# Dividing the first weight transfers between SyncE and GpSimd in an eight-batch LoRA feed-forward kernel

## The chip, the cores and the metric

The kernel runs on one core of one Trainium2 chip. The metric is the device time of one execution in microseconds; each kernel is executed several times and the median of the runs is compared. A profiled execution of the kernel before gives the trace that is read here.

## The reference, cut to what matters

Eight batches of 128 tokens with 512 features. In the first layer each batch is multiplied with the weight of its own adapter, picked from 16 by an index that is an input (`itok_B_0_15`); the result goes through a scaled dense weight and is added to x. In the second layer a dense weight with a small picked LoRA pair is followed by a base weight and eight experts whose mixture a softmax sets.

```python
x = x + L0_ffn(L0_cond(x, itok_B_0_15, L0_cond_weight), L0_ffn_weight, scale, bias)
x = x + L1_ffn(L1_cond(x, L1_cond_weight, bias, lora_A, lora_B, itok_B_0_4), W_org, down, up, keys, Wq)

# L0_cond: each batch has the weight of its adapter
w = weight[adapter_ids]
return jnp.einsum('bsi,boi->bso', x, w)

# L0_ffn: a weight scaled by blocks of 128 x 128
out = jnp.einsum('bsi,oi->bso', x, w_deq) + bias
```

## The kernel before, in words

Everything is fp32. Most products are made in three passes of a split into a high and a low part, for which ScalarE rounds the high part (`_hi`) and VectorE subtracts it to get the low one (`_lo`); the first three batches of the first layer (`DIRECT = 3`) skip the split and multiply the fp32 chunks as they come, a chunk taking TensorE four pass instructions (line 706).

All weights stream through eight staging buffers of 128 x 1024 fp32, 512 KB each (`staged`, `STAGES = 8`). The list `stream` (lines 74 to 78) gives the order of the chunks, two to a 512 x 512 weight: number 0 and 1 are the adapter of batch 0, 2 and 3 of batch 1, 4 and 6 of batch 2, 5 and 7 are the two halves of the dense weight `wd`, 8 and 9 the adapter of batch 3, and so on through all adapters, `w1`, `worg`, `down` and `up`. Chunk n lies in buffer n mod 8.

SyncE issues all of them from one queue, in that order (lines 229 to 262). It first reads all eight adapter indices into registers (line 244); then it walks the stream, and from chunk 8 on it waits until the chunk that held the buffer before has been consumed (`wait_consumed`, line 233: `a_done` for a direct chunk, which counts TensorE's finished chunks of the first layer, `wd_lo` for `wd`). Ahead of a batch's first chunk it also issues the batch's tokens, 256 KB (`load_x`, line 242; batch 0's come from ScalarE's queue, line 291). Each buffer has a semaphore `stage_in`, which a landed chunk raises by 16.

```python
            adapters = nc.values_load_multi_w_load_instructions(
                adapter_ids[0:1, 0:B], engines=[mybir.EngineType.SP], min_val=0, max_val=N_ADAPT - 1)[1]
            for n, (kind, b, c) in enumerate(stream):
                if n >= STAGES:
                    wait_consumed(stream[n - STAGES])
```

TensorE starts with 11 products of zeros (`WARM_UP`, line 873), then does the chunks of batch 0 (`stage_a`, lines 691 to 714), and for each later batch the first chunk, the transposes of the batch before (`turn_y`, line 724), and the second chunk. After batch 2 comes the first half of the dense stage (`stage_f0_first`, line 754): one part that needs the first half of `wd`, the transposes of batch 2, and a second part that needs the second half (`wd_lo` at 4).

A half of `wd` is scaled in place by VectorE (`scale_wd`, line 484, two instructions a half), rounded by ScalarE (`split_wd`, line 322) and split by VectorE (line 490, through line 469). Both engines work through hand-written lists (lines 401 to 463 and 601 to 670), in which these steps stand behind the splits of the batches' results (`split_y`).

GpSimd builds the identity for the transposes and some constants (lines 267 to 273), waits until three batches have been copied out (`y_copied`, line 275), and then reads the LoRA labels one by one and issues the LoRA transfers (lines 276 to 286). Its transfers run on a queue of their own, which the profile calls software_dynamic (q0); SyncE's queue is hardware_dynamic q1.

Of the kernel before, what the change touches and what calls it, by code (L numbers as in the profile page):

```python
# [43 lines left out]
def adaln_ffn_program(nc, xT, adapter_ids, labels, w0, wd, wd_scale, bias0, w1, bias1,  # L44
                      lora_a, lora_bT, worg, down, up, keysT, wqT, out):
    B, _, KT, S = xT.shape
    N_ADAPT, _, WCOLS = w0.shape
# [15 lines left out]
    CHUNKS = KT // CK  # L63
    CCOLS = CK * FEAT
    STAGES = 8
    WARM_UP = 11
    W0_SLOTS = 4
    DIRECT = 3
# [5 lines left out]
    stream = chunks_of(*(("w0", b) for b in range(DIRECT - 1)))  # L74
# [2 lines left out]
    stream += chunks_of(*(("w0", b) for b in range(DIRECT, B - 1)), ("w1", 0), ("w0", B - 1))  # L77
    stream += chunks_of(("worg", 0), ("down", 0), ("up", 0))
    chunk_no = {key: n for n, key in enumerate(stream)}

    def is_direct(key):
        return key[0] == "w0" and key[1] < DIRECT
# [23 lines left out]
    with ExitStack() as ctx:  # L106
# [3 lines left out]
        def sem(name):  # L110
            return ctx.enter_context(nc.semaphore(name))
# [5 lines left out]
        staged = [sb(f"staged{i}", [P, CCOLS]) for i in range(STAGES)]  # L117
# [54 lines left out]
        coeff_ps = misc_bank[:, 32:32 + KT * B].rearrange("p (t b) -> p t b", b=B)  # L172

        stage_in = [sem(f"stage_in{i}") for i in range(STAGES)]
        x_in = [sem(f"x_in{b}") for b in range(B)]
        lora_a_in = [sem(f"lora_a_in{b}") for b in range(B)]
        small_in = {n: sem(f"{n}_in") for n in ("scale", "bias0", "bias1", "wq", "keys")}
# [24 lines left out]
        up_done, out_ready = sem("up_done"), sem("out_ready")  # L202

        block = ctx.enter_context(nc.Block())

        def f32(ap):
            return ap.bitcast(F32)
# [21 lines left out]
        @block.sync  # L229
        def _(sp):  # L230
            sources = {"wd": wd, "w1": w1, "worg": worg, "down": down, "up": up}

            def wait_consumed(key):
                if is_direct(key):
                    sp.wait_ge(a_done, CHUNKS * key[1] + key[2] + 1)
                elif key[0] == "wd":
                    sp.wait_ge(wd_lo, CK * (key[2] + 1))
                else:
                    sp.wait_ge(w_lo, splits_to[key])

            def load_x(b):
                sp.dma_start(x1[:, b, :, :], xT[b]).then_inc(x_in[b], 16)

            adapters = nc.values_load_multi_w_load_instructions(  # L244
                adapter_ids[0:1, 0:B], engines=[mybir.EngineType.SP], min_val=0, max_val=N_ADAPT - 1)[1]
            for n, (kind, b, c) in enumerate(stream):
                if n >= STAGES:
                    wait_consumed(stream[n - STAGES])
                if kind == "w0":
                    if b >= 1 and c == 0:  # L250
                        load_x(b)
                    src = w0[bass.ds(adapters[b], 1)].rearrange("a p n -> (a p) n")
                else:
                    src = sources[kind]
                sp.dma_start(staged[n % STAGES][:, :], src[:, c * CCOLS:(c + 1) * CCOLS])\  # L255
                  .then_inc(stage_in[n % STAGES], 16)
            for h in range(HALVES):
                for n, (m, _, b0, b1) in enumerate(out_tiles[h], tiles_before[h]):
                    sp.wait_ge(out_ready, n + 1)
                    sp.dma_start(out[h, m, :, b0:b1, :], half_x1(h, m)[:, b0:b1, :]).then_inc(out_stored[n], 16)  # L260
            for stored in out_stored:
                sp.wait_ge(stored, 16)


        @block.gpsimd
        def _(pool):
            nc.gpsimd.memset(ident[:, :], 0.0).then_inc(ident_zero, 1)
            pool.wait_ge(ident_zero, 1)
            nc.gpsimd.affine_select(out=ident[:, :], in_=ident[:, :], compare_op=ALU.not_equal, fill=1.0,
                                    base=0, pattern=[[-1, P]], channel_multiplier=1).then_inc(ident_ready, 1)  # L270
            for q in range(EPT):
                for r in range(EPT):
                    nc.gpsimd.memset(expert_rows[:, q, r * RE:(r + 1) * RE], float(q == r)).then_inc(expert_rows_ready, 1)

            pool.wait_ge(y_copied, DIRECT)
            for h in range(HALVES):
                for b in range(HB * h, HB * (h + 1)):
                    label = pool.value_load(labels[0:1, b:b + 1], min_val=0, max_val=N_LABEL - 1)
                    pool.dma_start(lora_a_sb[:, b, :, :],
                                   lora_a[bass.ds(label, 1)].rearrange("a p k r -> (a p) k r"))\  # L280
                        .then_inc(lora_a_in[b], 16)
                if h == 0:
                    for g in range(HB):
                        pool.dma_start(lora_b_sb[slot(g), :], lora_bT).then_inc(lora_b_in[g], 16)
            pool.dma_start(wq_sb[:, :, :], wqT).then_inc(small_in["wq"], 16)
            pool.dma_start(keys_sb[:, :], keysT).then_inc(small_in["keys"], 16)
# [3 lines left out]
        def _(act):  # L290
# [10 lines left out]

            def split_weight(kind, b, c):
                n = chunk_no[kind, b, c]
                act.wait_ge(stage_in[n % STAGES], 16 * (n // STAGES + 1))
                src = staged[n % STAGES][:, :].rearrange("p (k n) -> p k n", k=CK)
                if kind == "w0":
                    j = CHUNKS * b + c
                    if j >= CHUNKS * DIRECT + W0_SLOTS:
                        act.wait_ge(a_done, j - W0_SLOTS + 1)
                    nc.scalar.activation(w0_pair[j % W0_SLOTS][0][:, :, :], src, ACT.Copy).then_inc(w_hi, 1)  # L310
                    return
                if kind == "up":
                    act.wait_ge(group_done, group_no["F", 1, KT - 1] + 1)
                if kind in ("down", "worg"):
                    act.wait_ge(a_done, CHUNKS * B)
                hi = resident[kind][0]
                nc.scalar.activation(hi[:, c * CK:(c + 1) * CK, :], src, ACT.Copy).then_inc(w_hi, 1)  # L317
# [149 lines left out]
        def _(dve):  # L467
# [8 lines left out]
            def scale_wd(k):  # L476

                n = chunk_no["wd", 0, k // CK]
                if k == 0:
                    dve.wait_ge(small_in["scale"], 16)  # L480
                if k % CK == 0:
                    dve.wait_ge(stage_in[n % STAGES], 16 * (n // STAGES + 1))
                blocks = staged[n % STAGES][:, k % CK * FEAT:(k % CK + 1) * FEAT].rearrange("p (m n) -> p m n", m=KT)
                nc.vector.tensor_tensor(blocks, blocks, scale_sb[:, :, k:k + 1].to_broadcast([P, KT, P]), ALU.mult)\
                    .then_inc(wd_scaled, 1)
# [188 lines left out]
        def _(pe):  # L674
# [16 lines left out]
            def stage_a(b, c, meanwhile=None):  # L691

                n, j = chunk_no["w0", b, c], CHUNKS * b + c
# [2 lines left out]
                    pe.wait_ge(y_copied, b - 1)  # L696
                if direct:
                    pe.wait_ge(x_in[b], 16)
                    pe.wait_ge(stage_in[n % STAGES], 16 * (n // STAGES + 1))
                else:  # L700
                    pe.wait_ge(x_lo, b - DIRECT + 1)
                    pe.wait_ge(w_lo, splits_to["w0", b, c])
# [244 lines left out]
```

## Time and profile before

| What | us |
|---|---|
| median of 3 runs | 162.86 |
| lowest and highest run | 162.01, 163.42 |
| the profiled execution, its own time | 162.98 |
| its span, from the first to the last instruction | 161.3 |

The profile is read in times from the span's start. Engines are PE (TensorE), PEld (its weight loads), DVE (VectorE), ACT (ScalarE), POOL (GpSimd) and SP (SyncE); a name with a q (SPq, POOLq) is the engine's instruction queue, where register work and the issue of transfers stand. L255 is line 255 of the kernel before. PEclk is the clock that TensorE was granted, as a share of its full speed. The names `w` and `wd` in `staged<-w` and `staged<-wd` are the adapter weights (and `w1`) and the dense weight.

### The profile page before, as it was taken

What the parts mean: (1) busy time and instruction counts of PE and PEld (TensorE: products, weight loads), DVE (VectorE), ACT (ScalarE), POOL (GpSimd) and SP (SyncE); (2) the same over time, 40 slices, a digit from 0 to 9 for tenths busy, and PEclk for the clock granted to TensorE, in tenths of its full rate; (3) what the DMA queues carried; (4) which work ended last, traced back from release to release, by engine and by line L of the source; (5) the groups of instructions that cost most, each with busy time, mean ns of one, the idle gap of its engine ahead of it and who ended that gap; (6) DMA issues with size and microseconds to landing.
All of it is one profiled execution on the core that took longest, in us unless ns stands there. A gap on an engine that the chain in (4) does not pass through costs nothing.

```text
span 161.3 us, 2101 instructions
## 1 busy us (share of the span) xinstructions
PE 152.5 (95%) x780; PEld 126.2 (78%) x780; DVE 77.0 (48%) x137; ACT 58.2 (36%) x111; POOL 8.5 (5%) x24
## 2 busy tenths in 40 slices
PE   7349999999999999999999999999999999999993
PEld 7324459879988888998888888878888888889892
DVE  0000388959999796656690246425525413000231
ACT  3000359669687933712650531107343200000000
POOL 2000000216123000000000000000000000000000
PEclk9956999999999999999999999999999999999999
DMA  2299999999985500000000000000000024200224
GB/s 68 58 330 356 415 404 405 407 393 397 284 302 145 217 0 0 4 0 0 0 0 0 4 0 0 0 0 0 4 0 0 0 74 121 65 4 0 65 65 130
DMA packets 10074, 19.03 MB, mean 118 GB/s; under 512 B 1360, under 2 KB 5456, under 8 KB 10064
## 3 DMA queue, kind: packets, MB, share of 16 engines
q1 hardware_dynamic: 8992, 17.57, 30.8%
q0 software_dynamic: 496, 1.05, 2.0%
q10 hardware_dynamic: 576, 0.27, 0.6%
q8 instruction: 6, 0.10, 0.2%
q14 instruction: 4, 0.03, 0.1%
HBM read 16.79 MB, written 2.10 MB: 117 GB/s over the span
## 4 chain that ended last, share of the span: by engine, by line
PE 92%; SPq 3%; DMA 2%; issue 1%; DVE 0%
PE bank L678 26%; PE bank L679 26%; PE bank L680 26%; PE bank L706 8%; SPq L244 3%; DMA staged<-w 2%; PE bank L794 2%; PE bank L724 2%; PE bank L810 1%; PE bank L849 0%; PE bank L862 0%; DVE x L598 0%; PE bank L855 0%; SPq L255 0%
## 5 line engine op out<-in xcount | busy, mean ns | idle before, releaser
L678 PE MATMUL bank<-y_hi,wd_hi 128*128 128x256 f32 (+1 forms) x60 | 17.9, 298 | 0.0
L598 DVE TENSOR_TENSOR x<-bank,x 128x512 f32<-128x512 f32 (+1 forms) x9 | 5.7, 632 | 25.4 <-PE bank L680 25.4
L706 PE MATMUL bank<-staged,x 128*128 128x512 f32 x24 | 13.1, 698 | 4.7 <-DMA staged<-w 4.7
L679 PE MATMUL bank<-y_lo,wd_hi 128*128 128x256 f32 (+1 forms) x60 | 17.4, 290 | 0.0
L680 PE MATMUL bank<-y_hi,wd_lo 128*128 128x256 f32 (+1 forms) x60 | 17.4, 290 | 0.0
L469 DVE TENSOR_TENSOR y_lo<-bank,y_hi 128x512 fp32r<-128x512 f32 x8 | 5.5, 686 | 18.7 <-ACT y_hi L336 18.7
L706 PEld LDWEIGHTS bank<-staged,x 128*128 128x128 f32 x24 | 5.2, 228 | 10.6 <-issue 10.6
L679 PE MATMUL bank<-x1s_lo,w_hi 128*128 128x512 f32 x32 | 12.5, 390 | 0.0
L678 PE MATMUL bank<-x1s_hi,w_hi 128*128 128x512 f32 x32 | 12.5, 390 | 0.0
L680 PE MATMUL bank<-x1s_hi,w_lo 128*128 128x512 f32 x32 | 12.5, 389 | 0.0
L678 PEld LDWEIGHTS bank<-y_hi,wd_hi 128*128 128x128 f32 x60 | 11.4, 190 | 1.1 <-DVE y_lo L469 1.0
L679 PEld LDWEIGHTS bank<-y_lo,wd_hi 128*128 128x128 f32 x60 | 11.4, 191 | 0.2
L680 PEld LDWEIGHTS bank<-y_hi,wd_lo 128*128 128x128 f32 x60 | 11.4, 191 | 0.2
L329 ACT ACTIVATE y_tok<-bank 128x512 f32<-128x512 f32 x8 | 4.8, 596 | 17.8 <-PE bank L706 14.4
L469 DVE TENSOR_TENSOR worg_lo<-staged,worg_hi 128x1024 fp32r<-128x1024 f32 x8 | 9.7, 1224 | 2.2 <-ACT worg_hi L317 1.3
L344 ACT ACTIVATE x1s_hi<-x 128x512 fp32r<-128x512 f32 x8 | 5.0, 630 | 9.8 <-DVE x L515 9.8
L589 DVE SCALAR_TENSOR_TENSOR c_lo<-bank,coeffs,c_hi 128x128 fp32r<-128x128 f32 x16 | 4.5, 344 | 6.4 <-ACT c_hi L397 6.4
L469 DVE TENSOR_TENSOR down_lo<-staged,down_hi 128x1024 fp32r<-128x1024 f32 x6 | 7.1, 1219 | 0.3 <-ACT down_hi L317 0.3
L680 PEld LDWEIGHTS bank<-x1s_hi,w_lo 128*128 128x128 f32 x32 | 6.0, 188 | 1.3
L679 PEld LDWEIGHTS bank<-x1s_lo,w_hi 128*128 128x128 f32 x32 | 6.0, 188 | 1.2
L679 PE MATMUL bank<-c_lo,wd_hi 128*128 128x512 f32 (+1 forms) x20 | 6.9, 347 | 0.0
L678 PE MATMUL bank<-c_hi,wd_hi 128*128 128x512 f32 (+1 forms) x20 | 6.9, 347 | 0.0
(116 smaller groups left out, 349.4 us busy)
## 6 DMA issues: line engine op xcount, KB each, us to landing
staged<-w SPq DMA_DIRECT2D x18, 512.0 KB, 8.2
x<-xT SPq DMA_DIRECT2D x7, 256.0 KB, 7.4
out<-x SPq DMA_DIRECT2D x7, 256.0 KB, 2.6
staged<-wd SPq DMA_DIRECT2D x2, 512.0 KB, 9.9
staged<-worg SPq DMA_DIRECT2D x2, 512.0 KB, 7.2
staged<-down SPq DMA_DIRECT2D x2, 512.0 KB, 7.0
staged<-up SPq DMA_DIRECT2D x2, 512.0 KB, 4.6
lora_a_sb<-lora_a POOLq DMA_DIRECT2D x8, 64.0 KB, 4.9
```

What stands on the lines that cost most here:

```text
L244: adapters = nc.values_load_multi_w_load_instructions(adapter_ids[0:1, 0:B], engines=[mybir.EngineType.SP], min_val=0, max_val=N_ADAPT - 1)[1]
L329: nc.scalar.activation(y_tok[b % 2][:, :], y_bank[b % 2][:, :], ACT.Copy).then_inc(y_copied, 1)
L344: nc.scalar.activation(by_batch(x1_pair[0][:, m, :]), half_x1(h, m), ACT.Copy).then_inc(f_hi, 1)
L469: return nc.vector.tensor_tensor(out_lo, value, f32(hi), ALU.subtract)
L589: last = nc.vector.scalar_tensor_tensor(h_of[h][1][:, t, cols], bank[group_bank[g]][:, cols], coeffs[:, t, HB * h + b:HB * h + b + 1], f32 ...
L598: nc.vector.tensor_tensor(x1_tile, by_batch(bank[at][:, :])[:, b0:b1, :], x1_tile, ALU.add)\
L678: nc.tensor.matmul(acc, s_hi, m_hi, start=first, stop=False)
L679: nc.tensor.matmul(acc, s_hi, m_lo, start=False, stop=False)
L680: return nc.tensor.matmul(acc, s_lo, m_hi, start=False, stop=last)
L706: last = nc.tensor.matmul(y_bank[b % 2][:, :], x1[:, b, k, :], staged[n % STAGES][:, kk * FEAT:(kk + 1) * FEAT], start=k == 0, stop=k == K ...
L724: last = nc.tensor.transpose(t_bank[:, k * P:(k + 1) * P], y_tok[b % 2][:, k * P:(k + 1) * P], ident[:, :])
L794: last = nc.tensor.matmul(misc_bank[:, cols], a_tile, part[:, k, cols], start=k == 0 and part is x1_pair[0], stop=k == KT - 1 and part is ...
```

## The change

SyncE reads only batch 0's index ahead of its first transfer, issues the two chunks of batch 0 and the tokens of batches 1 and 2, and then reads the five indices of batches 3 to 7. GpSimd reads the indices of batches 1 and 2 as its first work, and after its constants it waits until chunk 0 has landed and issues chunks 2 to 7. These six get semaphores of their own, `early_in`, and the helper `landed` gives the one to wait for, with the count that a later filling of the same buffer needs on `stage_in`. From chunk 8 on all is SyncE's as before, but a batch's tokens are issued ahead of the wait for the buffer instead of behind it.

```diff
         stage_in = [sem(f"stage_in{i}") for i in range(STAGES)]
+        early_in = [sem(f"early_in{i}") for i in range(STAGES - CHUNKS)]
...
+        def landed(n):
+
+            if CHUNKS <= n < STAGES:
+                return early_in[n - CHUNKS], 16
+            fills = n // STAGES + (n % STAGES < CHUNKS)
+            return stage_in[n % STAGES], 16 * fills
...
-            adapters = nc.values_load_multi_w_load_instructions(
-                adapter_ids[0:1, 0:B], engines=[mybir.EngineType.SP], min_val=0, max_val=N_ADAPT - 1)[1]
-            for n, (kind, b, c) in enumerate(stream):
-                if n >= STAGES:
-                    wait_consumed(stream[n - STAGES])
-                if kind == "w0":
-                    if b >= 1 and c == 0:
-                        load_x(b)
-                    src = w0[bass.ds(adapters[b], 1)].rearrange("a p n -> (a p) n")
-                else:
-                    src = sources[kind]
+            def load_chunk(n, adapter=None):
+                kind, b, c = stream[n]
+                src = sources[kind] if kind != "w0" else w0[bass.ds(adapter, 1)].rearrange("a p n -> (a p) n")
                 sp.dma_start(staged[n % STAGES][:, :], src[:, c * CCOLS:(c + 1) * CCOLS])\
                   .then_inc(stage_in[n % STAGES], 16)
+
+            first = sp.value_load(adapter_ids[0:1, 0:1], min_val=0, max_val=N_ADAPT - 1)
+            for n in range(CHUNKS):
+                load_chunk(n, first)
+            for b in range(1, DIRECT):
+                load_x(b)
+            later = nc.values_load_multi_w_load_instructions(
+                adapter_ids[0:1, DIRECT:B], engines=[mybir.EngineType.SP], min_val=0, max_val=N_ADAPT - 1)[1]
+            for n in range(STAGES, len(stream)):
+                kind, b, c = stream[n]
+                if kind == "w0" and c == 0:
+                    load_x(b)
+                wait_consumed(stream[n - STAGES])
+                load_chunk(n, later[b - DIRECT] if kind == "w0" else None)
...
         @block.gpsimd
         def _(pool):
+            early = nc.values_load_multi_w_load_instructions(
+                adapter_ids[0:1, 1:DIRECT], engines=[mybir.EngineType.Pool], min_val=0, max_val=N_ADAPT - 1)[1]
...
+            pool.wait_ge(stage_in[0], 16)
+            for n in range(CHUNKS, STAGES):
+                kind, b, c = stream[n]
+                src = wd if kind == "wd" else w0[bass.ds(early[b - 1], 1)].rearrange("a p n -> (a p) n")
+                pool.dma_start(staged[n][:, :], src[:, c * CCOLS:(c + 1) * CCOLS]).then_inc(early_in[n - CHUNKS], 16)
...
-                act.wait_ge(stage_in[n % STAGES], 16 * (n // STAGES + 1))
+                act.wait_ge(*landed(n))
```

VectorE's wait in `scale_wd` (line 482) and TensorE's in `stage_a` (line 699) change in the same way as ScalarE's.

On SyncE, at the start of the program, this stood before; `staged0` to `staged7` are the eight buffers, `x1` the tokens, and ISA rows are the register instructions of a read or of an address:

```order
L244 TENSOR_LOAD adapter_ids_ptr
L244 TENSOR_LOAD adapter_ids
L244 ISA x16
L255 ISA
L255 DMA staged0<-w0 128x1024
L255 ISA
L255 DMA staged1<-w0 128x1024
L242 DMA x1<-xT 128x512
L255 ISA
L255 DMA staged2<-w0 128x1024
```

Now, on the same engine at the same place (the lines are those of the changed kernel), the list is read in two pieces:

```order
L259 TENSOR_LOAD adapter_ids_ptr
L259 TENSOR_LOAD adapter_ids
L259 ISA x2
L256 ISA
L256 DMA staged0<-w0 128x1024
L256 ISA
L256 DMA staged1<-w0 128x1024
L251 DMA x1<-xT 128x512 x2
L264 TENSOR_LOAD adapter_ids_ptr
L264 REGISTER_ALU
L264 TENSOR_LOAD adapter_ids
L264 ISA x10
```

The 16 register instructions ahead of the first transfer have become 2, buffers 2 to 7 are gone from the queue, both token transfers follow the two chunks, and 10 register instructions stand behind them.

On GpSimd, between its constants and its LoRA transfers, nothing stood between these two rows before:

```order
L273 MEMSET expert_rows 8x64 x4
L278 TENSOR_LOAD labels_ptr [waits y_copied]
```

Now the wait for chunk 0 and the six chunks stand there:

```order
L290 MEMSET expert_rows 8x64 x4
L296 ISA [waits stage_in0]
L296 DMA staged2<-w0 128x1024
L296 ISA
L296 DMA staged3<-w0 128x1024
L296 ISA
L296 DMA staged4<-w0 128x1024
L296 DMA staged5<-wd 128x1024
L296 ISA
L296 DMA staged6<-w0 128x1024
L296 DMA staged7<-wd 128x1024
L301 TENSOR_LOAD labels_ptr [waits y_copied]
```

The six transfers have moved from SyncE's queue to GpSimd's in the same order among themselves, behind one wait.

## Rows read from the trace of the kernel before

**Rows 1.** The page, first part: busy us, share of the span, instructions.
```profile
PE 152.5 (95%) x780; PEld 126.2 (78%) x780; DVE 77.0 (48%) x137; ACT 58.2 (36%) x111; POOL 8.5 (5%) x24
```

**Rows 2.** Chain that ended last, 0 to 12 us: start us, us, what.
```profile
0.88 0.85 SPq L244
...
1.75 2.00 SPq L244
...
3.79 0.17 SPq L244
...
5.61 0.15 SPq L244
...
6.03 4.02 DMA staged<-w
```

**Rows 3.** Transfers issued at 6.03, 10.34, 10.74 and 14.49: KB, us to landing.
```profile
staged<-w SPq DMA_DIRECT2D x1, 512.0 KB, 4.0
...
staged<-w SPq DMA_DIRECT2D x1, 512.0 KB, 9.7
...
staged<-wd SPq DMA_DIRECT2D x1, 512.0 KB, 10.6
...
staged<-w SPq DMA_DIRECT2D x1, 512.0 KB, 8.8
```

**Rows 4.** Windows: length, busy by engine, then PEclk, DMA share, GB/s.
```profile
7.00:7.50 0.50, 0.00 (x0) 0.00 (x0) 0.00 (x0) 0.00 (x0) 0.00 (x0) 1.00 0.36 115
7.00:9.20 2.20, 0.00 (x0) 0.00 (x0) 0.00 (x0) 0.00 (x0) 0.00 (x0) 0.70 0.85 236
14.50:15.00 0.50, 0.50 (x2) 0.26 (x1) 0.00 (x0) 0.00 (x0) 0.00 (x0) 0.78 1.00 397
16.00:18.00 2.00, 2.00 (x9) 0.99 (x8) 0.00 (x0) 0.60 (x1) 0.00 (x0) 1.00 1.04 426
```

**Rows 5.** The same chain, 10 to 27 us: TensorE's chunks and transposes.
```profile
10.19 7.63 PE bank L706 x12
...
18.26 3.44 PE bank L706 x8
...
22.13 1.72 PE bank L706 x4
...
26.72 0.44 PE bank L724 x4
```

**Rows 6.** Timeline: start us, us, engine, line, out<-in; warm-up, and VectorE on wd1.
```profile
1.21 4.27 PE L873 MATMUL bank<-zeros 128*128 128x128 f32 x22 [1.21 <-DVE zeros L601]
...
23.41 1.28 DVE L484 TENSOR_TENSOR staged<-staged,scale_sb 128x512 f32<-128x512 f32 x2
...
25.04 1.29 DVE L469 TENSOR_TENSOR wd_lo<-staged,wd_hi 128x512 fp32r<-128x512 f32 x2 [0.35 <-ACT wd_hi L322]
```

**Rows 7.** Line 279, GpSimd's LoRA transfers: ns min/median/max, first and last start us.
```profile
L279 POOLq MOVE lora_a_sb<-lora_a x8: 29/29/29, 27.5 to 49.9; - x8
L279 POOL DMA_DIRECT2D lora_a_sb<-lora_a x8: 534/537/674, 28.2 to 50.4; - x8
...
DMA to landing us min/median/max: 2.1/4.9/5.8
```

**Rows 8.** DMA queues from 28.2 to 32.0: packets, MB, share of 16 engines.
```profile
q1 hardware_dynamic: 490, 1.52, 101.4%
q8 instruction: 1, 0.02, 1.7%
```

**Rows 9.** DMA queues from 32.0 to 32.5.
```profile
q1 hardware_dynamic: 40, 0.14, 71.9%
q0 software_dynamic: 22, 0.06, 32.7%
```

**Rows 10.** DMA queues from 41.5 to 42.5.
```profile
q1 hardware_dynamic: 36, 0.13, 58.5%
q0 software_dynamic: 47, 0.09, 44.3%
```

**Rows 11.** DMA queues from 49.0 to 49.2, after GpSimd's issue at 47.88.
```profile
q0 software_dynamic: 8, 0.03, 59.2%
```

More of the change, by code:

```diff
@@ L79, in adaln_ffn_program @@
     chunk_no = {key: n for n, key in enumerate(stream)}
+    assert DIRECT * CHUNKS + CHUNKS == STAGES
     def is_direct(key):
@@ L481, in scale_wd @@
                 if k % CK == 0:
-                    dve.wait_ge(stage_in[n % STAGES], 16 * (n // STAGES + 1))
+                    dve.wait_ge(*landed(n))
                 blocks = staged[n % STAGES][:, k % CK * FEAT:(k % CK + 1) * FEAT].rearrange("p (m n) -> p m n", m=KT)
@@ L698, in stage_a @@
                     pe.wait_ge(x_in[b], 16)
-                    pe.wait_ge(stage_in[n % STAGES], 16 * (n // STAGES + 1))
+                    pe.wait_ge(*landed(n))
                 else:
```

## The prediction, made before the changed kernel ran

> **What bounds the kernel now.** I read the page first. TensorE is busy for 152.5 us, 95% of the span [rows 1], so nearly every microsecond by which its dense work starts later or earlier goes through to the end, and the only large hole to look at is the front. Second, the chain of waits over the first 12 us [rows 2]: SyncE reads the adapter list (two loads of 0.85 and 2.00 us, then eight pairs of register instructions), issues the first transfer at 6.03, and TensorE's first real matmul starts at 10.19. The whole start is one chain: read, issue, 4.0 us until the chunk has landed [rows 3], matmul. I call the chunks of 512 KB by their order in the stream: c0, c1 (batch 0), c2, c3 (batch 1), c4, wd0, c5, wd1, then c8, c9 (batch 3), c10 and so on; x1, x2, x3 are the 256 KB token loads.
>
> Third, the windows [rows 4]: once the first bytes move the DMA engines are full, at 397 to 426 GB/s in the two late windows, so at 0.41 MB per us a chunk (0.524 MB) costs 1.28 us, and what lands when is a question of order. The granted clock is 1.00 until 7.5 and 0.70 in the mean from 7.0 to 9.2, so it falls to its lower level (1.2 GHz) at about 7.9, some 2.4 us after the warm-up matmuls end at 5.48 [rows 6]; 0.78 in the window from 14.5 puts its return to 2.4 GHz at about 14.7, 4.5 us after the first real matmul. Fourth, the chain over the front and TensorE's and VectorE's rows [rows 5, 6]: a chunk is four passes of 0.43 us at the full clock (3.44 for eight) and 0.86 at half. The margins are small: c5 is issued at 10.34 and lands 9.7 later, at 20.0, and its matmuls start at 22.13; wd1 lands at 10.74 + 10.6 = 21.3 and VectorE starts to scale it at 23.41 [rows 3, 5, 6]. Two microseconds of lateness of either is all that TensorE can take.
>
> **What goes.** SyncE reads one index instead of eight before its first transfer: seven register pairs go, from 3.79 to 5.61 in the chain [rows 2], 1.82 us. The two loads in front stay. So c0 is issued at 6.03 - 1.82 = 4.21, lands at 8.21 and TensorE starts at 8.37 instead of 10.19. That is the whole gain that is on the path: 1.82 us at most from the transfer itself. The clock can trim or raise it: at half clock until the same 14.7 the earlier start is worth (10.19 - 8.37) / 0.86 = 2.1 passes of 0.43, 0.9 us; if the clock comes back 4.5 us after the first matmul, as now, the full 1.82.
>
> **What is moved.** x1 and x2 follow c1 directly on SyncE's queue: 1.05 MB behind c0, 2.6 us at 0.41, so all of it has landed by 10.8. After that SyncE's queue is empty for a while, since its second read (0.85 + 2.00 + five pairs of 0.26, after the last issue at about 6.1) ends at 10.3. Behind this read stands x3, wanted by ScalarE only after its work on wd1, past 24 us, and c8, which has to wait for c0's matmuls anyway, until 8.37 + 4 x 0.86 = 11.8: the read is hidden there. GpSimd's own read (2.85 us for the same two loads, by SyncE's rows) delays the identity, which is first needed by the transposes behind c2, at 17.8: nothing.
>
> **What is added.** GpSimd waits for c0 (8.21), and only then issues c2, c3, c4, wd0, c5, wd1, so the wait holds six transfers, and TensorE, ScalarE and VectorE wait for those. From its register move to the start of a DMA instruction GpSimd took 0.65 us (27.5 to 28.2), and 0.53 to 0.67 for each one [rows 7]; the first begins at 8.95 and the sixth is out by 12.3, earlier than any of them is due on the engines. From the start of such an instruction to its first bytes the trace has two cases. The 64 KB issued at 28.18, with SyncE's queue full, had no byte moved until 32.0, 3.8 us later [rows 7, 8], and then went through in the next half microsecond [rows 9]; the one at 47.88, with the engines nearly idle, moved 0.03 MB from 49.0 to 49.2, some 1.2 us later [rows 11], and is the one that landed after 2.1 [rows 7]. SyncE's queue runs dry at 10.8 here, so I take 11.0, near the quiet case, and keep 10.2 and 12.8 as bounds.
>
> The Trainium skill (DMA: Bandwidth & Descriptors, section Specifications) gives about 1 us to the first byte for transfers of GpSimd and 0.6 us for SyncE's. The quiet row agrees, the full one is four times that; by the rule alone c2 would start at 10.0 and the sum below would be about +0.4 instead of +1.4.
>
> **The sum.** From then on two queues feed the same engines. Where both had work at once they moved like amounts: from 41.5 to 42.5 GpSimd's 0.09 MB against SyncE's 0.13 MB, 44.3% against 58.5% of the engines' time [rows 10], and the 64 KB of 32.0 passed beside 0.14 MB of a full queue [rows 9]. I take half each, 0.205 MB/us. What was one queue in the order of need becomes two, and SyncE's half carries c8, c9, x4 and c10, which are not due for a long time.
> - SyncE's side: x3 issued at 10.4, first bytes 1.3 us later, as for c0 (6.03 to the window of 7.0 to 7.5 [rows 4]), so 11.7 to 13.0; c8 issued at 12.2, from 13.5; c9 when c1's matmuls end (14.1 to 15.0), from 15.8 to 16.7. It is empty for some 0.9 us in all after 11.7.
> - GpSimd's side, up to the end of c5 (five chunks, 2.62 MB): alone from 11.0 to 11.7 and in those 0.9 us, 1.6 us x 0.41 = 0.66 MB; the other 1.96 MB at 0.205 take 9.6 us. End: 11.0 + 0.7 + 0.9 + 9.6 = 22.2. A chunk's landing trails its bytes by 0.8 us (from 7.0 to 9.2 the windows pass 2.2 x 236 GB/s = 0.52 MB, c0 whole, which landed at 10.0 [rows 3, 4]). c5 lands at 23.0, wd1 0.524 / 0.205 = 2.6 us later, at 25.6: 3.0 and 4.3 us later than before.
> - TensorE: c5's matmuls start at 23.2 instead of 22.13 and end at 24.9; the first part of the next stage (2.87 us from 23.85 to the transpose at 26.72) and the transpose of 0.44 [rows 5] bring it to 28.2. The second part needs wd1 scaled and split, 2.92 us from the first scale to the last split (23.41 to 26.33 [rows 6]): 25.6 + 2.9 = 28.5, with the start 28.6, where it was 27.16. TensorE is dense behind it, so the end moves by the same 1.4 us.
>
> 162.98 us (the profiled execution: span 161.3 and 1.7 around it) + 1.4 = 164.4. The profiled execution lies 0.1 above the median of the runs, 162.86, so I leave it there: 0.9% slower. The gain of the start is spent on transfers that overtake.
>
> Ends of the sum: c2 from 10.2: GpSimd has 0.2 MB more by 11.7, 1.0 us, so +0.4. c2 from 12.8: 0.41 MB less, 2.0 us, so +3.4. A share of 0.43 (44.3 of 102.8) instead of half: 11.1 us instead of 9.6 for the 1.96 MB and 0.4 more for wd1, again near +3.4. A share of 0.6: 8.0 instead of 9.6 us, wd1 2.1 us sooner, and the start's gain of 0.9 us is what is left at the best: -0.2. The forecast's own range is 162.8 to 166.4.
>
> **Rivals.**
> 1. GpSimd's transfers keep the lead, and the kernel is faster. They are all issued by 12.3, c8 not before 12.2, and if the engines served them in the order of issue, or gave GpSimd two thirds, c2 would end at 12.3, c3 at 13.6, x3 at 14.2, c4 15.5, wd0 16.8, c5 18.1, wd1 19.4, landing by 19 and 20.4. Due with a start 1.82 us earlier are 20.3 and 21.6, so nothing waits and the whole shift stays: 161.2, with 162.1 and 160.3 for the clock coming back at the same moment or sooner. It decides as soon as SyncE's c8 and c9 get less than a third of the bytes from 13.5 on. For it: the six are in their rings first. Against: [rows 9], where bytes of GpSimd, once they moved, passed beside a full queue of SyncE that had been issued before them.
> 2. GpSimd's transfers start late each time, as at 28.18, and get less than half: c5 and wd1 two and more microseconds later still than in my sum, 166.5 to 168. For: that was the rule while the queue was full (3.8 us). Against: SyncE's queue runs dry at 10.8.
> 3. The lateness just eats the gain: c5 at 22 and wd1 at 24.1, and TensorE arrives where it did, 162.9. It needs a share of about 0.55.
> 4. The start doesn't move by 1.82: both engines load the list at the same time, and SyncE's two loads lengthen; with 1 us of that, c0 lands at 9.2, and as all after it hangs on c0, 165.3.
>
> **How the numbers follow.** Forecast 0.48, rival 1 0.27, rival 2 0.07, rival 3 0.12, rival 4 0.06. About 1% (1.6 us) is what a measurement of this kernel can tell from no change. Of the forecast's weight 0.29 lies above +1.6 us and 0.19 below; rivals 2 and 4 add 0.13 to slower; rival 3 is within 1%, and of rival 1 0.22 is faster by more and 0.05 within. Slower 0.42, within 1% 0.36, faster 0.22. The range for 8 in 10 goes from rival 1's middle, 161.0, to 166.5; the likeliest case's own is 162.8 to 166.4.
>
> **What would show it.** Right: SyncE's first transfer at 4.2, TensorE's first real matmul near 8.4; the software queue and SyncE's queue with like bytes from 13 to 22 us; TensorE waiting for a DMA of GpSimd for 1 to 3 us before c5, at about 21 to 23, and again or nearly so for the scaled wd1; c8 landed by about 17 instead of 14.49 + 8.8 = 23.3 [rows 3]. Wrong: no idle time of TensorE between 10 and 29 us, with wd1 landed by 21.5 (rival 1); a wait already at c2 or c3 (rival 2); the first matmul after 9 us (rival 4).

## The result, and the profile after

The changed kernel takes 161.3 us in the median of four runs (160.71 to 163.78) beside 162.85 for the kernel before, run on the same chip. The ratio is 0.988, with a 95% interval of 0.984 to 0.992: faster by 1.2%, where 0.9% slower had been forecast. An execution now and then falls into a slower state, here the one of 163.78: ratios, here and below, leave such executions out, and medians and spreads of runs keep them. The profiled execution took 160.71 us with a span of 159.0, 2.3 less than before. It is the fastest of the four and the only one whose mean granted clock was 1.000 (0.989 in the other three), so not all of the 2.3 us is in the median. TensorE is busy for 151.4 us instead of 152.5 [rows 1]:

```profile
PE 151.4 (95%) x780; PEld 125.8 (79%) x780; DVE 77.2 (49%) x137; ACT 58.6 (37%) x111; POOL 11.7 (7%) x30
```

The chain that ended last, over the front, answers to [rows 2, 5]; the columns are the same:

```profile
0.87 0.88 SPq L259
1.79 0.84 SPq L259
3.13 4.12 DMA staged<-w
7.38 0.59 issue
8.00 5.13 DMA staged<-w
13.27 1.96 PE bank L729 x4
15.22 0.44 PE bank L747 x4
15.66 3.43 PE bank L729 x8
19.09 0.44 PE bank L747 x4
19.53 1.87 PE bank L729 x4
```

The second load of the list takes 0.84 us for one value (2.00 for eight before), c0 is issued at 3.13 instead of 6.03, and TensorE starts at 7.39 instead of 10.19. c5's four passes, the last row, start at 19.53 instead of 22.13. TensorE's timeline has the hole in between, which answers to the first row of [rows 5]:

```profile
7.39 3.67 PE L729 MATMUL bank<-staged,x 128*128 128x512 f32 x8 [1.34 <-DMA staged<-w]
13.27 1.96 PE L729 MATMUL bank<-staged,x 128*128 128x512 f32 x4 [2.21 <-DMA staged<-w]
```

c0 and c1 take 3.67 us for eight passes, the full clock's 0.43 and a little more each, and TensorE then waits 2.21 us for c2. Over the front that is its last wait for a chunk. The balance up to the end of c2: the start is 2.80 us earlier, the twelve passes take 3.67 + 1.96 = 5.63 us instead of 7.63, and the wait takes 2.21 back: 2.80 + 2.00 - 2.21 = 2.59. Of these 2.6 us 2.3 arrive at the end; VectorE's waits for the two halves of `wd` (1.4 us in all, none over 0.9) are what it has of new waits there.

Landings, as in [rows 3], of the chunks issued at 8.00 (c2), 10.23 (c5), 10.75 (wd1) and 13.86 (c8):

```profile
staged<-w POOLq DMA_DIRECT2D x1, 512.0 KB, 5.1
...
staged<-w POOLq DMA_DIRECT2D x1, 512.0 KB, 9.1
staged<-wd POOLq DMA_DIRECT2D x1, 512.0 KB, 10.9
...
staged<-w SPq DMA_DIRECT2D x1, 512.0 KB, 8.3
```

So c5 lands at 19.3 and wd1 at 21.65. Why they came so early is in two views. The first is line 264, SyncE's second read: ns min/median/max, first and last start.

```profile
L264 SPq FUSED_REGOPS  x5: 147/147/169, 12.0 to 13.1; - x5
L264 SPq SEQ_ASSERT  x5: 18/18/18, 12.3 to 13.3; - x5
L264 SPq TENSOR_LOAD <-adapter_ids_ptr x1: 2212/2212/2212, 5.1 to 5.1; - x1
L264 SPq ALU_OP  x1: 56/56/56, 7.3 to 7.3; - x1
L264 SPq TENSOR_LOAD <-adapter_ids x1: 4580/4580/4580, 7.4 to 7.4; - x1
```

The two loads take 2.21 and 4.58 us instead of 0.85 and 2.00, and the read ends at 13.3; x3 and c8 stand behind it in SyncE's queue and go out at 13.34 and 13.86, though c0's matmuls had freed c8's buffer by about 9.1 (7.39 + 4 x 0.43). The second view is the DMA queues (packets, MB, share of 16 engines), from 9.2 to 17, from 17 to 18 and from 19 to 20:

```profile
q0 software_dynamic: 621, 2.29, 90.0%
q1 hardware_dynamic: 26, 0.03, 1.2%
...
q0 software_dynamic: 82, 0.30, 76.7%
q1 hardware_dynamic: 47, 0.10, 24.7%
...
q1 hardware_dynamic: 71, 0.22, 53.7%
q0 software_dynamic: 59, 0.22, 53.0%
```

Until 17 us GpSimd's chunks have the engines almost to themselves: 2.29 of their 3.15 MB (six chunks). The windows (length, PE busy, PEclk, DMA share, GB/s) answer to [rows 4] and show two things more: in this execution the clock stays up, and the engines, busy by their share, moved less than before from 8 to 16 us, 290 GB/s in the mean instead of 341.

```profile
8.00:10.00 2.00, 2.00 (x6) 1.00 0.74 261
10.00:12.00 2.00, 1.06 (x3) 1.00 0.95 260
12.00:14.00 2.00, 0.73 (x2) 1.00 0.95 328
14.00:16.00 2.00, 2.00 (x9) 1.00 0.92 309
16.00:18.00 2.00, 2.00 (x6) 1.00 1.02 400
```

Such a stretch is not the second queue's alone: the kernel before has 285 GB/s from 12 to 14 us, and `e14` below, on one queue, 248 from 10 to 12. Only from 17 us on do SyncE's transfers move, x3 first, and from 19 to 20 us the two queues move the same 0.22 MB. The prediction had x3 share from 11.7 and the chunks from 13.5 on.

### The profile page after: what moved, and what is told of

Its sections match the earlier page's. It is cut to its first block, busy times and chain, and to the rows that moved or that the text cites. A ratio compares the mean times of both kernels' runs of the same rounds, so it can differ in the third digit from the quotient of the medians.

```text
span 159.0 us, 2107 instructions
## 1 busy us (share of the span) xinstructions
PE 151.4 (95%) x780; PEld 125.8 (79%) x780; DVE 77.2 (49%) x137; ACT 58.6 (37%) x111; POOL 11.7 (7%) x30
## 4 chain that ended last, share of the span: by engine, by line
PE 90%; DMA 6%; SPq 1%; issue 1%; DVE 0%; POOLq 0%
PE bank L701 27%; PE bank L702 26%; PE bank L703 26%; DMA staged<-w 6%; PE bank L729 5%; PE bank L817 2%; PE bank L747 2%; SPq L259 1%; PE bank L833 1%; PE bank L872 0%; PE bank L885 0%; DVE x L621 0%; PE bank L878 0%; POOLq L296 0%; SPq L256 0%
## 5 line engine op out<-in xcount | busy, mean ns | idle before, releaser
L729 PE MATMUL bank<-staged,x 128*128 128x512 f32 x24 | 11.2, 602 | 3.6 <-DMA staged<-w 3.6
L729 PEld LDWEIGHTS bank<-staged,x 128*128 128x128 f32 x24 | 4.2, 189 | 8.5 <-issue 8.2
```

The source lines that it names most:

```text
L729: last = nc.tensor.matmul(y_bank[b % 2][:, :], x1[:, b, k, :], staged[n % STAGES][:, kk * FEAT:(kk + 1) * FEAT], start=k == 0, stop=k == K ...
```

## The experiments

The theory after the result: two queues do share evenly, as forecast; the changed kernel escapes it because SyncE's second read runs beside chunk transfers, ends 3 us later than forecast and so keeps x3 and c8 off GpSimd's chunks. Two rivals. A: GpSimd's transfers lead because they are in their rings first, whatever SyncE does (the prediction's rival 1). B: it is the granted clock, which stayed at 1.00 in the profile, that brought the gain. Where constants stand for indices, the reading of those indices is left out, and they hold the values of this input.

### The second read taken away

`e1` puts constants for the five later indices, `e2` also holds c8 until c4 has landed.

```diff
-            later = nc.values_load_multi_w_load_instructions(
-                adapter_ids[0:1, DIRECT:B], engines=[mybir.EngineType.SP], ...)[1]
+            later = [15, 13, 4, 6, 2]
...
                 wait_consumed(stream[n - STAGES])
+                if n == STAGES:
+                    sp.wait_ge(early_in[2], 16)
```

(the last two lines in `e2` alone)

> The five indices of batches 3 to 7 are constants of this input instead of being read, so SyncE's second read (2.21 + 4.58 us of loads and five register pairs, ending at 13.4 in the changed kernel) is left out. Theory 1 (the read held SyncE back and so kept GpSimd's six chunks alone on the engines): chunk 8 is issued near 9.6, when chunk 0 is consumed, instead of 13.86; from about 11 both queues move bytes; chunk 6 lands after 21 instead of 19.3 and chunk 7 after 23.5 instead of 21.7; TensorE waits for them and the time is 162.3 to 164. Theory 2 (the order has slack, the gain is the start and the clock): 161.3 within 0.5.

> As the run without the second read (the five indices are constants), but SyncE waits until chunk 4 has landed (16.2 us in the changed kernel) before it issues chunk 8. Theory 1: SyncE stays off the engines as it did during its read, GpSimd's chunks land as in the changed kernel, and the time is 160.7 to 161.6, one to two us less than without the wait. Theory 2: the wait changes nothing, both are alike within 0.5.

`e1`: 166.22 us, 1.019 of before (1.012 to 1.026). c8 is issued at 9.74, and the queues from 18 to 20 us, then TensorE's and VectorE's waits for transfers up to 30 us (in total, times, longest), are these:

```profile
q0 software_dynamic: 118, 0.42, 51.8%
q1 hardware_dynamic: 121, 0.40, 49.4%
...
PE bank L728 <- DMA staged<-w: 8.3, 4, 2.2
...
DVE staged L506 <- DMA staged<-wd: 6.3, 2, 5.0
```

The halves are even, c5's matmuls start at 24.45 instead of 19.45, and a kernel with less to do is 5 us slower than the changed one, more than either theory expected. A is not settled by it, since c8 was issued ahead of wd0, c5 and wd1 here (10.08 to 11.12); `e4` below settles it. The Trainium skill (DMA: Bandwidth & Descriptors, section Queues, rings and completion order) says that each DMA engine takes turns between the queue rows that have work; the even halves agree.

`e2`: 163.08 us in the median of ten widely spread runs (161.15 to 171.29), 0.994 (0.991 to 0.998). Held until 17.36, c8 leaves the early chunks alone again (c5 at 19.96), and that is the test of the theory: `e1` and `e2` differ in the hold alone, and with it the 4.5 us at c5 come back. But it is slower than the 160.7 to 161.6 expected, with two new waits in the profile up to 60 us, of ScalarE for a LoRA transfer and of TensorE for ScalarE:

```profile
ACT lora_a_parts L376 <- DMA lora_a_sb<-lora_a: 2.6, 1, 2.6
...
PE bank L748 <- ACT y_tok L353: 1.9, 1, 1.9
```

From 40 to 50 us, where the changed kernel's TensorE is busy throughout, 1.9 us are lost. That the late c8, with all the chunks behind it, is the reason is likely, but not tested apart.

### GpSimd's part alone

`e4` lets SyncE read all eight indices ahead of c0, as before, and leaves the six chunks to GpSimd; `e11` is `e4` with c8 held until c4 has landed, as in `e2`.

```diff
-            first = sp.value_load(adapter_ids[0:1, 0:1], min_val=0, max_val=N_ADAPT - 1)
+            adapters = nc.values_load_multi_w_load_instructions(
+                adapter_ids[0:1, 0:B], engines=[mybir.EngineType.SP], ...)[1]
+            first, later = adapters[0], adapters[DIRECT:]
...
-            later = nc.values_load_multi_w_load_instructions(...)
```

> SyncE reads all eight indices ahead of its first transfer, as in the kernel before; GpSimd issues chunks 2 to 7 as in the changed one. First transfer at 6.0, first real matmul at 10.2, the clock at its lower level from about 8 to 14.7 as before. Theory 1: chunk 8 is issued at about 14, when chunk 0 is consumed, GpSimd's chunks come 2.8 us later than in the changed kernel and share the engines from 15 on; TensorE waits for chunk 6 or 7; 163.3 to 165.5. Theory 2: nothing waits, 162.9 within 0.6, the time of the kernel before.

> The run with GpSimd's part alone (SyncE reads all eight indices first), with SyncE held until chunk 4 has landed before it issues chunk 8. If it was the even sharing with SyncE's chunks that cost that run its 6.5 us: GpSimd's chunks come alone, chunk 7 lands by 24 instead of 28 or later, and 163 to 165, some 5 us less. If it was GpSimd's queue itself: 168 to 170 as without the hold.

`e4`: 169.23 us, 1.037 (1.030 to 1.044). Without the earlier start and without a slow read, GpSimd's part costs 6 us, more than expected, and VectorE waits 5.4 us for `wd`. Here all six of GpSimd's transfers are issued ahead of c8, the last at 13.70 and c8 at 14.26; still the halves are even from 20 to 22 us, which settles A:

```profile
L296 POOL DMA_DIRECT2D staged<-wd x2: 527/528/530, 12.7 to 13.7; - x2
...
14.26 2.48 SPq L256 DMA_DIRECT2D staged<-w  x2
...
q0 software_dynamic: 116, 0.41, 51.6%
q1 hardware_dynamic: 113, 0.41, 50.2%
```

`e11`: 169.62 in the median of four runs from 167.12 to 171.91, 1.029 (1.021 to 1.037). The expectation of 163 to 165 missed: holding c8 back returns less than 2 us of the 6. c5's matmuls start 3.2 us sooner than in `e4`, but still 1.8 later than in the kernel before (23.75 against 21.97 in the timeline). c8 went out at 21.34, and the stage after batch 2 did start 2.5 us sooner than in `e4`, but in the profile only 1.9 of that was left at the end. The late chunks kept SyncE's queue at work beside GpSimd's LoRA transfers, and ScalarE waited for one of these, which is the likely place of some of the rest:

```profile
q1 hardware_dynamic: 831, 2.85, 94.1%
q0 software_dynamic: 118, 0.25, 9.5%
...
ACT lora_a_parts L377 <- DMA lora_a_sb<-lora_a: 2.3, 1, 2.3
```

The queues are those from 40 to 48 us; the changed kernel's q1 moves 1.97 MB there, at 66.2%.

### SyncE alone, the read divided

`e3` reads one index, issues c0 and c1, and reads the other seven; `e8` reads three ahead of c0 and five behind chunk 7. Neither gives GpSimd anything to issue.

```diff
             adapters = nc.values_load_multi_w_load_instructions(
-                adapter_ids[0:1, 0:B], engines=[mybir.EngineType.SP], ...)[1]
+                adapter_ids[0:1, 0:DIRECT], engines=[mybir.EngineType.SP], ...)[1]
             for n, (kind, b, c) in enumerate(stream):
+                if n == STAGES:
+                    adapters += nc.values_load_multi_w_load_instructions(
+                        adapter_ids[0:1, DIRECT:B], engines=[mybir.EngineType.SP], ...)[1]
```

(`e8`; in `e3` the first read is a `value_load` of one index and the second stands at `n == CHUNKS`)

> All transfers stay on SyncE; it reads one index, issues chunks 0 and 1, then reads the other seven and goes on. If a read beside full DMA engines is slow (2.21 + 4.58 us of loads in the changed kernel): chunk 2 is issued at 11 to 13 instead of 7.6, TensorE, which starts at 7.4, waits 3 to 5 us for it, and the time is 162.5 to 164.5. If the read costs its 0.85 + 2.00 us as at the start: chunk 2 is issued at about 9, lands at 13, and the time is 160.5 to 161.5.

> All transfers stay on SyncE in the old order; SyncE reads three indices ahead of the first transfer (loads of 0.88 and 2.01, three register pairs) and the other five behind chunk 7. Theory 1 (what counts is that the early chunks come alone and in order): first transfer at about 4.7, first real matmul at 8.9, chunks 2 to 7 land 1.3 us earlier than in the kernel before, chunk 8 is issued when the second, slow read is done (about 17), still in time; 160.8 to 162. Theory 2 (what counts is GpSimd's queue beside SyncE's): not faster than 162.3.

`e3`: 165.81 us, 1.014 (1.008 to 1.020). `e8`: 164.3 in the median of ten runs (162.72 to 170.86), 1.006 (1.003 to 1.010). Both are slower than the theory's range; `e8`'s number is the one that theory 2 gave, but its trace shows the read as the reason. In `e3` TensorE started about as expected, at 7.59; in `e8` the first transfer went out at 5.19 instead of 4.7, as the load of three values took 2.41 us. In both the second read took the start's gain back. `e8`'s is at line 248:

```profile
L248 SPq TENSOR_LOAD <-adapter_ids_ptr x1: 3293/3293/3293, 10.5 to 10.5; - x1
...
L248 SPq TENSOR_LOAD <-adapter_ids x1: 4044/4044/4044, 13.9 to 13.9; - x1
```

7.3 us for two loads, so c8 went out at 19.79 and ScalarE waited 2.5 us for chunks of the next batches. In `e3` the loads took 2.56 and 2.77, c2 went out at 11.9 and TensorE waited 4.94 us for it.

### What hangs on GpSimd: its wait, its queue, x2

`e9` drops GpSimd's wait for c0, `e6` issues the six chunks from ScalarE, with the read of their indices and the wait, `e12` lets GpSimd issue x2 behind c3 instead of SyncE ahead of its second read.

```diff
-            pool.wait_ge(stage_in[0], 16)
...
-            for b in range(1, DIRECT):
-                load_x(b)
+            load_x(1)
...
+                if n == 2 * CHUNKS - 1:
+                    pool.dma_start(x1[:, 2, :, :], xT[2]).then_inc(x_in[2], 16)
```

(the first line is `e9`'s, the rest `e12`'s)

> The changed kernel without GpSimd's wait for chunk 0, so its six transfers are issued from about 5.6, while SyncE's two chunks and tokens are on their way. If two queues always share evenly: chunk 0 and above all chunk 1 land later (chunk 1 by about 1 us, at 9.5), chunk 2 sooner than 13.1 by 0.5 to 1.5; TensorE's wait for chunk 2 of 2.2 shrinks to about 1.3; 160.3 to 161.3. If the wait for chunk 0 protects the start: first matmul at 8.3 or later, 161.8 to 163.

> The changed kernel with GpSimd's part (the read of two indices, the wait for chunk 0, the issue of chunks 2 to 7) on ScalarE's queue. If GpSimd's start of a transfer (0.65 us ahead of its instruction, 0.53 for each, 1.2 to the first byte) is what makes TensorE wait 2.2 us for chunk 2: it lands 0.5 to 1 us sooner, and the time is 160.3 to 161. If the slow stretch of the engines from 9 to 15 us (250 to 350 GB/s) is what sets it: TensorE still waits 2 us, 161.0 to 161.8.

> The changed kernel with the tokens of batch 2 issued by GpSimd behind chunk 3 instead of by SyncE ahead of chunk 2. They are 256 KB that TensorE needs only with chunk 4. If the order of bytes is what sets TensorE's wait: chunk 2 lands 0.6 us sooner (12.5), the wait of 2.2 becomes 1.6, and 160.4 to 161.1. If chunk 2 is set by GpSimd's start: no change, 161.3 within 0.4.

`e9`: its four runs spread from 161.8 to 169.55, median 166.64, too far for a verdict. Its profile, of the 161.8, shows one thing: c2's wait shrinks from 2.21 to 0.73 us and c5 starts at 17.82, and the second read, with the engines full sooner, takes 2.15 and 7.86 us:

```profile
L264 SPq TENSOR_LOAD <-adapter_ids x1: 7863/7863/7863, 7.4 to 7.4; - x1
```

c8 then goes out at 17.07, and ScalarE waits 2.3 us for chunks and 1.4 for a LoRA transfer. `e6`: 161.82, 0.989 (0.984 to 0.994), the changed kernel's time, with a wait of 2.13 us for c2. So the wait at c2 is not GpSimd's slowness to issue. `e12`: 165.12, 1.011 (1.004 to 1.018). Its second read took 2.23 and 2.39 us, c8 went out at 11.43, and TensorE's waits came back, 0.47 us ahead of c4 and this ahead of c5:

```profile
22.18 1.95 PE L730 MATMUL bank<-staged,x 128*128 128x512 f32 x4 [2.48 <-DMA staged<-w]
```

One 256 KB transfer moved to the other queue cost 3.8 us, where a gain or no change was expected. The profile's account is that the engines beside the read were emptier (a share of 0.41 from 8 to 10 us instead of 0.74), the read was shorter, and c8 came sooner; x2 itself, now ahead of c4 on GpSimd's queue, is not told apart from that.

### The clock

`e5` is the kernel before with 24 warm-up products, `e7` the changed one with 16.

```diff
-WARM_UP = 11
+WARM_UP = 24
```

> The kernel before with 24 instead of 11 warm-up products of zeros, so that TensorE is at work until about 10. If the clock is a large part of the gain: the granted clock stays at its upper level through the first chunks, which take 3.4 us instead of 5.9 for eight passes, and the time is 160.3 to 161.5, as fast as the changed kernel or faster, if the chunks land in time (chunk 2 at 14.3, so TensorE would wait for it). If the clock is only a small part: 162.3 to 162.9.

> The changed kernel with 16 instead of 11 warm-up products, so that TensorE is at work until about 7.4, when chunk 0 has landed. If the executions in which the clock falls once (granted clock 0.989 in most) are what keeps the median above the profiled 160.7: the median comes down to 160.3 to 161. If the wait for chunk 2 is what makes the clock fall: no change, 161.0 to 161.6.

`e5`: 161.93 us over ten runs, 0.994 (0.992 to 0.997), between the two expectations. The first eight passes took 3.67 us, as in the changed kernel, and c5 started at 20.65 instead of 21.97 in the timeline before:

```profile
10.54 3.67 PE L706 MATMUL bank<-staged,x 128*128 128x512 f32 x8 [1.76 <-DMA staged<-w]
14.55 1.96 PE L706 MATMUL bank<-staged,x 128*128 128x512 f32 x4 [0.34 <-DMA staged<-w]
```

The clock alone is worth 0.9 us, so B is a part and not the whole. `e7`: 162.88 over ten runs (160.99 to 165.0), 0.996 (0.992 to 1.000): no help, and outside both expectations. In its profile the wait of 2.3 us for c2 stayed and c2's four passes took 2.86 us instead of 1.96, with the clock at 0.57 from 14 to 16 us. But executions whose clock stayed at 1.000 took 162.7 to 163.0 as well, so the clock is not the whole reason, which stays open.

### One queue, and the read out of its way

`e10` is the kernel before with one index read and constants for the other seven. The other three read all eight. In `e13` ScalarE reads batch 0's index and issues c0 and c1, while SyncE reads all eight and issues the rest. `e14` keeps everything on SyncE and moves only the register checks: an index's pair (`FUSED_REGOPS`, `SEQ_ASSERT`) now stands ahead of its first transfer, and `e15` is `e14` with 16 warm-up products.

```diff
             adapters = nc.values_load_multi_w_load_instructions(
-                adapter_ids[0:1, 0:B], engines=[mybir.EngineType.SP], min_val=0, max_val=N_ADAPT - 1)[1]
+                adapter_ids[0:1, 0:B], engines=[mybir.EngineType.SP],
+                skip_runtime_bounds_check_because="each index is checked ahead of its first use below")[1]
+            adapters = list(adapters)
...
+                    if c == 0:
+                        adapters[b] = nc.s_assert_within(adapters[b], 0, N_ADAPT - 1)
                     src = w0[bass.ds(adapters[b], 1)].rearrange("a p n -> (a p) n")
```

(`e14`)

> SyncE reads one index ahead of its first transfer and issues every chunk itself, in the old order; the indices of batches 1 to 7 are constants of this input, their reading is left out. This is the start without any price. Theory 1 (early chunks alone and in order): first matmul at 7.4, chunk 2 lands near 11.4 and chunk 7 near 18.5, 2.9 us sooner than in the kernel before, the clock falls at most once, and the time is 159 to 160.5, faster than the changed kernel. Theory 2 (two queues are worth something of their own): not faster than the changed kernel's 161.3.

> The kernel before with one part of the change done in another way: ScalarE, behind the transfer of x0, reads batch 0's index alone and issues c0 and c1; SyncE reads all eight indices from the start, as before, and issues x1, c2, c3, x2, c4, wd0 and all the rest in the old order. GpSimd issues none of them, and no list is read once the engines are full. Theory (what costs is a list read beside full engines and two queues that share; the earlier start alone is worth its whole time): c0 issued near 3.6, first real matmul near 7.8, SyncE's first transfer near 6.1 and c2 landed by 11.5, so no wait at c2 of over 0.5 us; c5's matmuls near 18; 158 to 160 us. Rival a (the version without any later read was fast only because SyncE's queue was never interrupted between c1 and c2): the gap of 2.5 us between c1's issue and c2's brings a wait at c2 of 1.5 to 2.5, and it ends where the changed kernel does, 161 to 162. Rival b (two engines that read the list at once lengthen each other's loads): SyncE's list load over 3 us, c2 issued after 7.5, 162 to 164.

> The kernel before on one queue and with one read of all eight indices (0.85 and 2.00 us, as before), but each index's pair of register checks stands ahead of its own first transfer instead of all eight pairs ahead of c0; nothing is left out, and neither GpSimd nor ScalarE issues any chunk. Theory (one order of need on one queue, and no list read beside full engines, keeps all of the earlier start): first transfer at 6.03 - 7 x 0.26 = 4.2, first real matmul at 8.4, no wait at c2 of over 0.5 us, c8 issued between 10 and 13 without harm to the early chunks; 1.1 us later than the version without the read (first transfer at 3.10, 158.4), so 159.0 to 160.3, and up to 0.9 more if the clock falls in the gap of 2.4 us between the warm-up and c0. Rival (the earlier start gives nothing beyond what the second queue's transfers bring): 161.5 to 163.

> The kernel with the checks later, and 16 products of zeros instead of 11, which carry TensorE to about 8 us, just ahead of c0. If the gap ahead of c0 costs the clock in the run with 11, this one is 0.5 to 1 us faster than it, 158.8 to 159.6; if the clock stays up in both, they are equal within 0.4.

`e10`: 158.44 us, 0.974 (0.968 to 0.980), even below the range expected. First transfer at 3.10, no wait but the first, and c5 starts at 17.45:

```profile
7.67 5.63 PE L705 MATMUL bank<-staged,x 128*128 128x512 f32 x12 [1.40 <-DMA staged<-w]
...
17.45 1.88 PE L705 MATMUL bank<-staged,x 128*128 128x512 f32 x4
```

The whole of the earlier start and of the clock stays when one queue carries all in the order of need. `e13`: 161.16, 0.989 (0.985 to 0.992), the changed kernel's time and rival a's number, not the theory's 158 to 160. c0 went out at 3.51, but the first bytes of x1, SyncE's first transfer, issued at 5.14, moved only from about 8.9 on, c2 landed at 13.1, and TensorE's first twelve passes took this:

```profile
7.74 8.43 PE L712 MATMUL bank<-staged,x 128*128 128x512 f32 x12 [1.47 <-DMA staged<-w]
```

Its passes start 0.86 us apart up to 13 us, the pace of half the clock in [rows 5], though the granted clock reads 1.00 in every window from 6 to 20 us. Why is open; with c2 at 13.1 a faster TensorE would have waited for most of it.

`e14`: 160.67, 0.984 (0.981 to 0.987). `e15`: 160.05, 0.981 (0.978 to 0.984), beside the same runs of the kernel before, and with all eight indices read and checked. `e15`'s interval lies just below that of the changed kernel (0.984 to 0.992), so it beats both; `e14`'s overlaps it. In `e14` the first transfer goes out at 4.27 and TensorE starts at 8.36, as the theory said, but it waits 0.86 us for c2:

```profile
8.36 3.67 PE L710 MATMUL bank<-staged,x 128*128 128x512 f32 x8 [2.09 <-DMA staged<-w]
12.89 1.95 PE L710 MATMUL bank<-staged,x 128*128 128x512 f32 x4 [0.86 <-DMA staged<-w]
```

c8 goes out at 11.12, earlier than in `e12`, where that cost two waits; on one queue it costs nothing, because it stands behind wd1. `e14` is 0.4 us above the range given for a clock that stays up, and the wait at c2 is the likely place; `e15`'s gain over `e14`, 0.6 us, lies within what was expected of a clock that falls, and though both profiles read 1.00, the mean granted clocks of the runs bear that out: `e14`'s two at 1.000 took 160.07 and 160.19 us and its three at 0.988 and 0.989 took 160.67 to 160.79, while all five of `e15` were at 1.000, with 159.88 to 160.22.

## Why the prediction was wrong, step by step

What failed is one sentence of the part on what is moved: SyncE's second read "(0.85 + 2.00 + five pairs of 0.26, after the last issue at about 6.1) ends at 10.3", and c8 behind it goes out at 12.2. The durations were those of a read at the start of the program, beside 0.27 MB of other transfers. Beside chunks the same read took 2.21 + 4.58 us; it ended at 13.3, with a first transfer 1.1 us earlier than assumed, and SyncE's queue had its first bytes not 1.3 us after the issue of x3 but 3.7, at about 17. The sum took the read as hidden behind c0's matmuls, which were to set c8 loose at 12.2; in fact they ended at about 9.1 and the read held c8 for more than 4 us. `e1` shows what the sum would have met without it: even halves, and slower than before.

- *The start.* Forecast: first transfer at 4.21, TensorE at 8.37, 1.82 us gained. Measured: 3.13 and 7.39, 2.80 gained. The term was undersized: the text kept both loads as they were, and a load of one value took 0.84 us, not the 2.00 of eight values. `e10`, with this start and nothing else, gained 4.2 us or so (0.974 of 162.85), start and clock together.
- *The clock.* The gain was given as 0.9 to 1.8 us, with a fall of the clock as before. In the profile it did not fall, TensorE having idled 1.34 us instead of 4.7; in the other executions the mean was 0.989, and the two of them that the ratio takes were 0.4 and 0.8 us longer. `e5` prices that at 0.9 us in the kernel before. In the changed kernel the wait for c2 swallows the time won on c0 and c1.
- *GpSimd's issue and first bytes.* Forecast: the first issue 0.74 us after c0's landing, first bytes 2 us after it. Measured: 0.75 (7.25 to 8.00), bytes from 9 to 10. Right. But the stream then ran at 260 to 328 GB/s from 8 to 16 us, not at 0.41 MB per us, and c2 landed at 13.1. This is the wait at c2, which the text had named as the mark of rival 2 and had not put into the sum. The rate of 0.41 had been read from two late windows; the kernel before itself moved 341 GB/s in the mean from 8 to 16 us.
- *Even halves.* Right where both queues had work: 0.22 and 0.22 MB in the changed kernel's microsecond from 19, 0.42 and 0.40 in `e1`, 0.41 and 0.41 in `e4`. What they cost was sized too small: +1.4 us with the start's gain in it, where `e1` has +3.2 (0.0194 x 162.85).
- *Where it decides.* Rival 1's time, 161.2, came out, but not for its reason. Its condition, that c8 and c9 get less than a third from 13.5 on, was met only because they weren't there.

Set out by the issue of c8, the runs of two queues with the earlier start, which differ in other ways too, are these: 9.74 (`e1`) 166.2; 11.43 (`e12`) 165.1; 13.73 (`e7`) 162.9; 13.86 (changed) 161.3; 14.35 (`e6`) 161.8; 17.36 (`e2`) 163.1. `e9`, at 17.07, spread too far. The two earliest are the slowest: c8 takes half the bytes from chunks that are due. Among the others the issue of c8 alone sets no order, as `e7` beside the changed kernel shows. That the changed kernel has the lowest time among them is luck: it is due to the length of a read that nobody set.

Open: why the engines move less in some stretches of the front (260 to 328 GB/s in the changed kernel), where the rest of `e11`'s loss lies, `e7`'s time, and `e13`'s half pace.

## What to carry to other kernels

Price an operation by a row with the same neighbours: a read of registers that took 2.85 us at the start of the program took 6.8 beside transfers. When an instruction is slower or faster than assumed, ask what stands behind it in its queue, and whether that helps or collides. Transfers with one order of need did best on one queue here; before splitting them, look for what can be moved behind the first one without a second queue, as the register checks could here (0.984 instead of 0.988, and 0.981 with a longer warm-up).

## What the runs showed of the hardware

- A register load of the list at the start, beside x0 and small transfers, took SyncE 0.84 us for one value and 2.00 for eight (1.25 in `e13`), and GpSimd 2.01 for two. Beside chunk transfers SyncE's took 2.39 (`e12`) to 7.86 us (`e9`), and the load of its pointer 2.15 to 3.29 instead of 0.85. Not every load there is slow: GpSimd's of one LoRA label, from 23 to 44 us in the changed kernel, took 0.49 to 0.89. Whether the engine, the queue or the number of values makes the difference, no run separates.
- The first bytes on SyncE's queue came 2.9 to 4.3 us after the issue when another queue was at work (c8 in `e1` and `e4`; 3.7 for x3 in the changed kernel, about as much for x1 in `e13`), 1.3 us or so when the engines were quiet.
- A pair of register checks costs 0.17 us of instructions and 0.26 with the gaps; seven pairs ahead of the first transfer were 1.8 us of the program.
